# Gated delta-rule decoder layer: norm sums on column tiles, an unmasked copy of k*k by ScalarE, and the seam between groups laid over the end of the group before

## The diff under test

Four parts. (1) The sums of squares: `ones` (128x32) is stationary and the squares stream, each sequence on a column tile of its own; the rows are copied out by ScalarE and two transposes bring them back to one column per sequence, a head later. (2) `kkm` is copied from PSUM by ScalarE without the mask; VectorE still masks `qkm`. (3) Layer norm, turning, gate matmuls and gate functions of the next group stand between the last value heads' work, in buffers of their own (in `gam`), with an early load of x (`xin`); the copy in `xg` for the residual is loaded later. The gate matmuls use an fp32 copy `xT` in place of the two parts `xh`, `xl`; the last turn back uses banks 6 and 7. (4) The first loads of phase D are issued before the last group's store; its scores `T.sc` become one buffer in PSUM bank 3, and the sum over heads goes to the upper half of bank 2.

```diff
 # ScalarE
+                def copies(kh, n):
+                    act.wait_ge(a_kk, n + 1)
+                    nc.scalar.copy(kkm[:, bass.ds(kh, 1)]..., banks(4, 2, GB, 2, P)[:, :, 1, :]).then_inc(a_ev, 1)
+                    act.wait_ge(a_nmm, 2 * n + 3)
+                    nc.scalar.copy(nsq, bank(6)[:, 0:2 * P]).then_inc(a_ev, 1)
...
                         silu(k0 + 2 * j + i, i)
                         round_qk(k0 + 2 * j + i + 3, 1 - i, j + 1 + i)
                         conv0(2 * j + i + 2, i, k0 + 2 * j + i + 2)
+                        copies(2 * j + i, k0 + 2 * j + i)
...
                     unit(NU - 1, ...)
+                if not final:
+                    turned(g + 1)            # xT and xh, two copies each
                 round_out(n0 + NU - 2, 0, NU // 2 - 1)
                 squares(n0 + NU - 1)
                 round_out(n0 + NU - 1, 1, NU // 2 - 1)
+                if not final:
+                    gate_logs(g + 1)
 # VectorE
                 def masked(kh, n):
-                    dve.wait_ge(a_kk, n + 1)
+                    dve.wait_ge(a_ev, 2 * n + 2)
-                    nc.vector.tensor_tensor(kkm..., kk[:, :, 1, :], before..., ALU.mult).then_inc(a_mask, 1)
                     nc.vector.tensor_tensor(qkm..., kk[:, :, 0, :], upto..., ALU.mult).then_inc(a_mask, 1)
...
                         taps(2 * j + i + 1, 1 - i, k0 + 2 * j + i + 1)
+                        norms(2 * j + i - 1, k0 + 2 * j + i - 1)
                         split_qk(k0 + 2 * j + i + 3, 1 - i)
                         masked(2 * j + i, k0 + 2 * j + i)
...
+                if not final:
+                    ln_stats(g + 1, range(2, GB)); ln_means(g + 1)
                 w_half(n0 + NU - 1, 1)
+                    ln_apply(g + 1)
                 onorm(n0 + NU - 2); w_last(n0 + NU - 1, 1); gated(n0 + NU - 2, 0, NU // 2 - 1)
+                    ln_low(g + 1)
                 onorm(n0 + NU - 1); gated(n0 + NU - 1, 1, NU // 2 - 1)
+                    gate_sum(g + 1)
                 nc.vector.tensor_copy(xg_flat, banks(0, 2)).then_inc(c_back, 1)
+                    gate_decay(g + 1); gate_beta(g + 1)
-                nc.vector.tensor_copy(xg_flat, banks(4, 2)).then_inc(group_open, 1)
+                nc.vector.tensor_copy(xg_flat, banks(6, 2)).then_inc(group_open, 1)
 # TensorE
-                    for b in range(GB):
-                        for s in range(2):
-                            c = 2 * b + s
-                            ins = nc.tensor.matmul(bank(6)[:, c:c + 1], sq[:, b, s, :], ones[:, 0:1], start=True, stop=True)
+                def sums(n):
+                    pe.wait_ge(a_sq, n + 1)
+                    pe.wait_ge(a_ev, 2 * n + 1)
+                    for b in range(GB):
+                        ins = nc.tensor.matmul(bank(6)[b * SB:(b + 1) * SB, 0:2 * P], ones[:, 0:SB],
+                                               sq[:, b, :, :].rearrange("p s t -> p (s t)"), start=True, stop=True)
+                def norm_rows(n):
+                    pe.wait_ge(a_ev, 2 * n + 3)
+                    for q in range(2):
+                        ins = nc.tensor.transpose(bank(7)[:, q * P:(q + 1) * P], nsq[:, q * P:(q + 1) * P], ident[:, :])
...
                         project(i, k0 + 2 * j + i + 2)
+                        norm_rows(k0 + 2 * j + i - 1)
                         products(k0 + 2 * j + i)
+                        sums(k0 + 2 * j + i)
...
                 unit(last, 1, later2=False)
+                if not final:
+                    turn(g + 1)
                 step_a(last + 1, 0, this=False); gtrans(last - 1); outputs(last, 1); wout(last - 2); wout(last - 1)
+                if not final:
+                    gate_rows(g + 1)
                 gtrans(last); wout(last)
 # SyncE
                 for u in range(NU - 4, NU):
                     load_out(u, u % 2)
                     load_gate(u % 2, u // 2)
+                    if u == NU - 4 and not final:
+                        load_x(xin, g + 1, ld_x)
+                if final:
+                    phase_d_sync_early(...)
                 sp.wait_ge(group_open, g + 2)
                 # the store of the group to x1_dram
 # phase D
-    T.sc = c.take(2, XH, XH)
+    T.sc = ps[:, 3, 0:D].rearrange("p (h g) -> p h g", h=XH)
...
             pe.wait_ge(T.s_p2, t)
+            pe.wait_ge(T.s_v, t + 2 if live(T, s, 1, whole) else T.NB)
-                    ins = nc.tensor.matmul(ps[:, 3, k * P:(k + 1) * P], ...)
+                    ins = nc.tensor.matmul(ps[:, 2, D + k * P:D + (k + 1) * P], ...)
...
+                if m == 2:
+                    if live(T, s, -1, whole):
+                        pe.wait_ge(T.s_aT, t)
```

More of the change, by code:

```diff
@@ L120, in decoder_layer @@
         convb_raw, o = view(o, P)
[L121 to L129, removed]
+        spare = gam[:, 0:8].rearrange("p h b t -> p (h b t)")
+        xin = spare[:, 0:GB * D].rearrange("p (b d) -> p b d", b=GB)
+        xn = spare[:, GB * D:2 * GB * D].rearrange("p (b d) -> p b d", b=GB)
+        xT = spare[:, 2 * GB * D:3 * GB * D].rearrange("p (k n) -> p k n", k=DK)
+        ab_e, ab_y, ab_a, ab_l = [spare[:, 3 * GB * D + i * GB * HV:3 * GB * D + (i + 1) * GB * HV]
+                                  .rearrange("p (b n) -> p b n", b=GB) for i in range(4)]
+        gm = [view(0, 8, P)[0], view(3200, 8, P)[0]]
         qk_acc, o = view(0, 2, 2, TOK)
@@ L171, in bank @@
             return v
+        TURN = (2, 4)
+        ABP = bank(5)[:, 0:GB * 2 * HV].rearrange("p (b n) -> p b n", b=GB)
         def banks(i, n, *dims):
@@ L222, in decoder_layer @@
         a_sq = sem("a_sq")
+        a_ev = sem("a_ev")
         a_kk = sem("a_kk")
@@ L296, in _, with load_x, group @@
                 sp.dma_start(dst, src).then_inc(ld_small, 16)
+            def load_x(dst, g, landed):
+                sp.dma_start(dst[:, :, :], x[bass.ds(g * GB, GB)].rearrange("b p d -> p b d")).then_inc(landed, 16)
+            load_x(xin, 0, ld_x)
             qk_src = W_qkv.rearrange("(k p) n -> p k n", p=P)
             z_src = W_z.rearrange("(k p) n -> p k n", p=P)
-            with sp.Fori(0, NG) as g:
+            def group(g, final):
                 sp.wait_ge(group_open, g + 1)
@@ L363, in _ @@
                     load_gate(u % 2, u // 2)
+                    if u == NU - 4 and not final:
+                        load_x(xin, g + 1, ld_x)
+                if final:
+                    phase_d_sync_early(nc, sp, DV, x1_dram, ctx_in, Wq, Wk, Wv, Wo, bq, bk, bv, bo, w1, w2)
                 sp.wait_ge(group_open, g + 2)
                 sp.dma_start(x1_dram[bass.ds(g * GB, GB)].rearrange("b p d -> p b d"), x1s[:, :, :]).then_inc(st_x1, 16)
+            with sp.Fori(0, NG - 1) as g:
+                group(g, False)
+            group(NG - 1, True)
             sp.wait_ge(st_x1, 16 * (NG + 1))
-            phase_d_sync(nc, sp, DV, x1_dram, ctx_in, Wq, Wk, Wv, Wo, bq, bk, bv, bo, w1, w2, out)
+            phase_d_sync(nc, sp, DV, x1_dram, ctx_in)
         def substitute(eng, g):
@@ L403, in _, with ln_root @@
                                pattern=[[-1, P]], channel_multiplier=1).then_inc(masks, 1)
-            with pool.Fori(0, NG) as g:
+            def ln_root(g):
                 pool.wait_ge(ln_mv, GB * (g + 1))
@@ L504, in _ @@
                 low_parts(n0 + NU - 1, 1)
+            ln_root(0)
+            with pool.Fori(0, NG - 1) as g:
+                group(g, False)
+            group(NG - 1, True)
             phase_d_pool(nc, pool, DV, mhalf)
@@ L530, in _, with group @@
                 nc.scalar.activation(ab_l, ab_a, ACT.Ln, bias=1.0).then_inc(ab_act, 1)
-                nc.scalar.activation(ab_e, abp[:, :, 0:HV], ACT.Exp, scale=-1.0).then_inc(ab_act, 1)
+                nc.scalar.activation(ab_e, ABP[:, :, 0:HV], ACT.Exp, scale=-1.0).then_inc(ab_act, 1)
+            def group(g, final):
                 def round_qk(n, i, j):
@@ L587, in _ @@
                 conv0(KH - 2, 0, k0 + KH - 2)
+                copies(KH - 4, k0 + KH - 4)
                 silu(k0 + KH - 3, 1)
                 conv0(KH - 1, 1, k0 + KH - 1)
+                copies(KH - 3, k0 + KH - 3)
                 for i in range(2):
                     silu(k0 + KH - 2 + i, i)
+                    copies(KH - 2 + i, k0 + KH - 2 + i)
                 round_vz(ld_wv, v_proj, v_hi, g * NU, 0, 0, 0)
@@ L682, in _ @@
                 round_out(n0 + NU - 1, 1, NU // 2 - 1)
+                if not final:
+                    gate_logs(g + 1)
+            turned(0)
+            gate_logs(0)
+            with act.Fori(0, NG - 1) as g:
+                group(g, False)
+            group(NG - 1, True)
             phase_d_act(nc, act, DV, out)
@@ L699, in _, with ln_stats, ln_means @@
             nc.vector.tensor_scalar(decay_rows[:, 0, :], decay_rows[:, 0, :], -1.0, None, ALU.mult).then_inc(setup_v, 1)
-            with dve.Fori(0, NG) as g:
-                dve.wait_ge(ld_x, 16 * (g + 1))
-                for b in range(GB):
```

(110 more changed lines are left out.)

103 lines of the change are left out of this document (63 added, 40 removed).

## The computation

```python
mixed = silu(causal_conv1d(layernorm(x) @ W_qkv, conv_w) + conv_b)   # 16 q heads, 16 k heads, 32 v heads, each 128 wide
beta = sigmoid(xn @ W_b);  g = -exp(A_log) * softplus(xn @ W_a + dt_bias)
q = l2norm(q) / sqrt(128);  k = l2norm(k)                            # x * rsqrt(sum(x*x) + 1e-6)
# per step: S = S*exp(g_t); delta = b_t*(v_t - k_t S); S = S + k_t^T delta; o_t = q_t S
x = x + (rmsnorm(o) * gamma * sigmoid(xn @ W_z)) @ W_out
x = x + xattn(layernorm(x), ctx)      # 16x16 scores per token
x = x + ffn(layernorm(x))             # bitlinear, gelu, bitlinear
```

## The kernel as it stood

| | before |
|---|---|
| median of 3 runs | 2647.0 us (2646.78 to 2656.1) |
| the profiled execution, its own time | 2641.9 us |
| its span in the trace | 2640.2 us |
| PE, PEld busy | 2281.2 us (86%), 1708.4 us (65%) |
| DVE, ACT, POOL busy | 1994.1 us (76%), 1396.1 us (53%), 1156.2 us (44%) |
| mean granted TensorE clock | 0.926 of full speed |
| chain that ended last, by engine | PE 77%, DVE 8%, issue 5%, POOL 4%, ACT 3%, DMA 2% |

### Profiler output for the unedited kernel

The page is one execution under the profiler, slowest core; times in us unless marked ns, Lnnn a source line. Parts: engine busy times, 40 slices in busy tenths (PEclk is TensorE's granted clock), DMA queues, the critical chain, the costliest instruction groups (busy, mean ns, idle before and its releaser), DMA issues.

```text
span 2640.2 us, 54501 instructions
## 1 busy us (share of the span) xinstructions
PE 2281.2 (86%) x16140; PEld 1708.4 (65%) x16157; DVE 1994.1 (76%) x2915; ACT 1396.1 (53%) x2917; POOL 1156.2 (44%) x1220
## 2 busy tenths in 40 slices
PE   6988999958988999959898999679889999478886
PEld 3864777745855777637746777448547777366774
DVE  4987787826986788638886878359878877499996
ACT  3747555515746555426475555247465555136565
POOL 0440556521621555404504565306306555388871
PEclk9989999969989999869899999789899999689997
DMA  0105121110132212101051212101241111300000
GB/s 24 44 29 184 43 63 60 58 43 23 39 111 98 64 56 64 49 25 40 22 189 44 64 57 62 49 16 40 79 137 51 61 62 52 101 21 23 26 15 15
DMA packets 168164, 151.87 MB, mean 58 GB/s; under 512 B 13584, under 2 KB 143184, under 8 KB 168080
## 3 DMA queue, kind: packets, MB, share of 16 engines
q1 hardware_dynamic: 165776, 148.69, 18.1%
q10 hardware_dynamic: 2304, 2.10, 0.2%
HBM read 112.98 MB, written 37.75 MB: 57 GB/s over the span
## 4 chain that ended last, share of the span: by engine, by line
PE 77%; DVE 8%; issue 5%; POOL 4%; ACT 3%; DMA 2%; SPq 1%; DVEq 0%; ACTq 0%; POOLq 0%
PE ps L983 13%; PE ps L1059 8%; PE ps L1071 8%; PE ps L1128 8%; PE ps L1115 6%; PE ps L1107 5%; PE ps L1085 5%; PE ps L999 5%; PE ps L975 4%; PE ps L1007 4%; PE ps L1121 3%; PE ps L1792 2%; PE ps L1080 2%; PE ps L964 1%; POOL qkm L1415 1%
## 5 line engine op out<-in xcount | busy, mean ns | idle before, releaser
L429 POOL TENSOR_TENSOR diag<-gam,kkm x224 | 163.1, 728 | 371.7 <-DVE kkm L766 323.6
L853 DVE SCALAR_TENSOR_TENSOR arena<-ps,convwb,arena 128x508 f32<-128x508 f32 (+2 forms) x384 | 284.1, 740 | 36.9 <-DVE arena L853 17.1
L482 POOL TENSOR_TENSOR gl<-arena,gh 128x512 fp32r<-128x512 f32 x128 | 163.3, 1276 | 268.9 <-ACT gh L654 268.9
L756 DVE SCALAR_TENSOR_TENSOR arena<-ps,convwb,arena 128x508 f32<-128x508 f32 (+2 forms) x384 | 255.7, 735 | 11.0 <-issue 9.2
L983 PE MATMUL ps<-xh,wh 128*128 128x512 f32 x512 | 222.1, 434 | 42.3 <-DVE arena L853 24.0
L654 ACT CAST gh<-arena 128x512 fp32r<-128x512 f32 x128 | 79.2, 619 | 328.1 <-DVE arena L889 328.1
L416 POOL TENSOR_TENSOR wl<-w_raw,wh 128x256 fp32r<-128x256 f32 x128 | 95.1, 743 | 309.5 <-ACT wh L543 309.5
L1071 PE MATMUL ps<-arena 32*32 32x224 f32 (+3 forms) x4096 | 218.8, 313 | 0.0
L983 PE MATMUL ps<-xl,wh 128*128 128x512 f32 x512 | 204.1, 399 | 0.0
L983 PE MATMUL ps<-xh,wl 128*128 128x512 f32 x512 | 202.1, 395 | 0.0
L877 DVE TENSOR_TENSOR arena<-arena,ps 32x512 f32<-32x512 f32 x128 | 88.9, 694 | 149.4 <-PE ps L1085 149.3
(11 more groups left out here) (238 smaller groups left out, 5827.5 us busy)
## 6 DMA issues: line engine op xcount, KB each, us to landing
w_raw<-in_L_attn_W_qkv SPq DMA_DIRECT2D x256, 128.0 KB, 2.4
zs_scratch<-diag SPq DMA_DIRECT2D x64, 512.0 KB, 2.9
arena<-zs_scratch SPq DMA_DIRECT2D x128, 256.0 KB, 2.8
wo<-in_L_attn_W_out SPq DMA_DIRECT2D x128, 128.0 KB, 2.1
diag<-in_L_attn_W_z SPq DMA_DIRECT2D x64, 128.0 KB, 2.6
w_raw<-in_L_attn_W_z SPq DMA_DIRECT2D x32, 128.0 KB, 2.4
zw<-in_L_attn_W_z SPq DMA_DIRECT2D x32, 128.0 KB, 2.3
arena<-in_x SPq DMA_DIRECT2D x4, 512.0 KB, 3.7
```

The lines of the kernel that those rows point to most:

```text
L756: nc.vector.scalar_tensor_tensor(acc, bank(2 * i + part, GB, P)[:, :, 0:P - tap], convwb[:, tap, bass.ds(kh + part * KH, 1)], acc, ALU.mul ...
L853: nc.vector.scalar_tensor_tensor(acc, bank(2, GB, P)[:, :, 0:P - tap], convwb[:, tap, bass.ds(2 * kh + h + 2 * KH, 1)], acc, ALU.mult, ALU ...
```

## Measured

The edit saved 4.8% of the run time.

| | before | after |
|---|---|---|
| median | 2649.2 us (2646.8 to 2656.1, 4 runs) | 2521.7 us (2519.3 to 2532.1, 4 runs) |
| ratio | | 0.9522, 95% interval 0.9488 to 0.9556 |
| span of the profiled execution | 2640.2 us | 2530.4 us |
| PE, PEld busy | 2281.2, 1708.4 us | 2215.0, 1589.5 us |
| DVE, ACT, POOL busy | 1994.1, 1396.1, 1156.2 us | 1935.1, 1448.4, 1112.4 us |

The kernel is 127.5 us faster by the medians. The stages do not place the other 18 us of the difference between the medians.

The account below looks back on a forecast made before the run. A chain of TensorE work with holes at seams and phase D's entry, none in the key stage: 75 + 5 + 2 + 20 + 30 - 4 = 128 us, from 2647 to about 2520 us, 2485 to 2565 in 8 of 10 cases.

Parts of the forecast that it names:

- The seam: Between groups: 30.8 us serial chain moved ahead of the group's end, 6 us given back, 25 gained at each of three seams, 75.
- a higher clock: At the seams: perhaps 5 us more because TensorE idles less and its clock falls less.
- The entry of the last stage: Phase D, last store to VectorE's first work on loaded data, 21.7 us: loads issued early save some 20 us.
- the single score buffer: Phase D: with new waits, a risk costing 8 us in each of 16 tiles; part of the rival.
- The key rounds: Key stage: round from 6.29 to 5.8 us, sums from 1.68 to about 0.45; 30 us in 64 rounds, less 4.
- The rival: Column tiles run serially (rounds lose 27 us), phase D tiles dearer, seam saves nothing: about 2660 us; slower given 0.02.

## Afterwards

### Why the prediction came out right, and where its steps missed

The forecast was 2520 us (2485 to 2565), and 2521.7 was measured. That the sum was right is in part luck, as misses of opposite sign met: against the forecast of each term the traces show 15 us less at the seams and 3 less at the last stage's entry, 9 more in the key stages, 18 more in the last stage's tiles, which had no term, and 29 less around the value heads, which had none either. Together these make 110 us by the traces; the medians say 127.5, and the 18 us between the two are not placed.

**Main cause.** The largest part of the gain, 65 us net in the traces, comes from three holes closed between groups, and the rest in nearly equal parts, 35 and 34 us, from a shorter key-head round and from the last stage; 29 us were lost around the value heads. As that loss comes with the key-head parts, these are worth little in this trace (35 less 29); by the ratios to the kernel before, 0.9617 without them and 0.9522 with them, they are worth 25 us. The pause from a group's last copy to the next group's first decay matmul went from 31.8 to 2.9 us, 86.7 us in three seams. With all but the key-head parts of the change in place, the kernel was 102.4 us faster than before; with the key-head parts alone, 31.5 us.

**The seam: held, at 65 us for a forecast of 80.** The prediction took 30.8 us away three times and gave 6 back each time for work moved ahead of the group's end, 75 us. The traces show 86.7 less 13.8 for longer tails, 73; with the key heads of before in the changed kernel the tails cost more, 22, and the seams gave about 55 net. What was counted on top, 5 us by a higher clock, did not come: the stage from the first decay matmul to the first product became 7.7 us longer in four groups. The granted clock in the decay matmuls of the later groups was 0.92 to 0.94 after and 0.93 to 0.95 before: the shorter pause did not raise it there. Around the seam behind group 2 the clock did stand at its lower level (0.5) for 17 us (1103.3 to 1120.3) where it had stood there for 41 (1128.6 to 1169.5), but most of that time was the pause itself. What the traces show in the longer stage is a load that did not move: the first projection weights of a group are still fetched after the store of the group before has landed. ScalarE, whose cast of them stands ahead of its exponentials, waited 13.4, 13.4 and 12.0 us for them at the three seams, and its first exponential came 6.0 to 7.2 us after the first decay matmul where it had come 3.6 to 3.9 us after it. The decay matmuls of these three groups took 7.6 us longer in all. This places the loss, but no run fetched the weights earlier, so it is argued and not shown that the load is its cause.

**The entry of the last stage: held.** 20 us were forecast for loads issued ahead of the last store; from the last copy to the first large product 60.4 us became 43.7, 16.7 gained. Of these, 2.5 belong to the scores: with the scores in PSUM alone the same stretch took 57.9 us. The rest was read from the traces and not run alone.

**The last stage's tiles: missed, 18 us.** The prediction named the single score buffer only as a risk. In fact a tile fell from 17.95 to 16.74 us. Two passes of VectorE over 128x256 scores, with both inputs in SBUF, had taken 1609 and 917 ns beside GpSimd's 4.5 us products; with the scores in PSUM they take 432 ns. Moving the scores alone, in the kernel before, made the tile 16.77 us and the kernel 0.9880 of its time (0.9856 to 0.9903). In the kernel before, 29 of the 32 passes ran beside such a product and each ended 0.28 or 0.29 us after it, and the three beside none took 0.42 to 0.43 us. This was visible in advance: when two operations of one size and kind have means of 1609 and 917 ns, at least one of them is likely to be waiting for something. The Trainium skill, page "SBUF — State Buffer", section "Summary: rules for kernel authors", says that of a VectorE operation with two SBUF inputs and a GpSimd operation that reads SBUF the second to issue stands still until the first is done. The trace agrees: the pass at 2488.78 us ended 0.27 us after the GpSimd operation that had begun before it, and took 1.18 us where it takes 0.43 with the scores in PSUM.

**The key rounds: the size was close, the bound was another.** Forecast were 5.8 us a round, by ScalarE's and TensorE's work, with the four sums at 0.45 us; measured were 5.69, with the sums at 0.61 to 0.64, and 35.1 us gained in the stage where 26 were forecast. With the old sums put back into the changed kernel the round was 6.29 us again and the time 2557.5, though the unmasked copy stayed: TensorE's sums are the gain. What sets the 5.69 us is not shown, as no engine is busy all through a round. But GpSimd was left out of the list of engines. Its head (four block products and one power) takes 6.13 us, more than the new round, so it trails and ends the stage; without its three waits for its own last block the kernel took 2502.3 us in place of 2521.7, and the key stages 15.6 us less in all. Busy time hid this: 31.69 us in eight rounds is 3.96 a head, but the pauses between its dependent operations, 0.29 us before three of the blocks, 0.35 ahead of the power and 0.79 behind it, count too: with four blocks of 0.73 us and a power of 1.01 they make 5.9 us.

**The value heads: missed, 21 us the other way (8 more ahead of them).** In the profiled execution three of four value stages took 276 to 279 us in place of 270.7 with the same instructions. The windows view of the changed kernel, then of the kernel before:

```profile
798.30:1076.80 278.50, 274.13 (x2590) 209.43 (x2589) 215.29 (x339) 147.27 (x452) 152.66 (x179) 0.96 0.19 56
```

```profile
1398.70:1669.40 270.70, 266.36 (x2590) 203.91 (x2589) 214.64 (x337) 147.64 (x453) 152.87 (x179) 0.99 0.18 56
```

Counts are equal, and VectorE and ScalarE as busy; the granted clock is 0.96 where it was 0.99: 20.5 us at the lower level (0.5) from 4.6 us into the stage. In the 20 to 22 us ahead of the stage TensorE had two longer pauses, of 2.6 to 2.7 and 6.0 us in the kernel before and of 3.9 to 4.3 and 5.6 to 6.0 us in the kernel after. This is not the seam's doing: with the key heads of before and the new seam all four value stages took 270.7 to 270.8 us. It came with the key-head parts (two of four stages with these alone). Nor is it the sums on column tiles: with the old sums put back and only ScalarE's unmasked copy of k*k left of these parts, three of four stages took 273 to 279 us, one of them:

```profile
1372.80:1651.40 278.60, 274.23 (x2590) 209.56 (x2589) 215.32 (x339) 147.21 (x453) 152.62 (x179) 0.96 0.19 56
```

So it goes with that copy: with the data it leaves unmasked, or with the timing that it changes. k*k multiplied by ones in the kernel before, the same instructions on unmasked data, lost no time (ratio 1.0002, 0.9988 to 1.0015), though one of its four stages took 273.2 us. Over the traces of all eight kernels, 15 stages had a first pause of 3.9 us or more, and 11 of them took 271.4 to 278.6 us; 17 had one of 2.5 to 2.7 us, and of these only the one with 273.2 us took more than 270.9. This speaks for the timing, but no run changed the pause alone, and the cause stays open.

**The rival.** The way to the other side that the prediction gave, the column tiles one after another and dearer tiles of the last stage, did not happen, and its sum does not come out: 8 us in each of 16 tiles are 128 us, and with 27 us for the rounds some 2780 to 2800 us, not 2660, which fits 8 us over all tiles together.

### What to carry to other kernels

Read the long serial stretches of the chain of waits first; moving them into the idle time ahead gave most here, and a quarter to over a third of it came back in longer stretches around the seam (21.5 of 86.7 us in the kernel after, 32.3 of 86.9 with the key heads of before). Look at every load that still waits for the store at the seam, not only at the one that the chain showed before. Before an engine is relieved, work out for every other engine the length of its dependent sequence per round, pauses included, not its busy time: that is what will bound next. When one operation's mean differs between two places with the same shape, look for what runs beside it.

### What the runs showed of the hardware

- Four fp32 matmuls of 256 columns on four column tiles (128x32 stationary, other data streaming into each) took 0.61 to 0.64 us together, against 1.73 for four of the same columns over the full width: 2.8 times as fast. The Trainium skill, page "TensorE: Matmul & The Clock Gate", section "Why this matters for your kernels", says that small-M matmuls on distinct column groups run concurrently, 2.38 times as fast for three tiles; the trace agrees that they overlap, and shows no case of three.
- A VectorE pass of 128x256 with two SBUF inputs that began during a GpSimd product of 128x2048 ended 0.28 or 0.29 us after it, in 29 of 29 cases; alone it took 0.42 to 0.43 us.
- GpSimd's power of 128x1 in the last stage had a mean of 4050 ns beside VectorE's 4.43 us product of two SBUF inputs, 675 ns when only the scores, one input of that product, had moved to PSUM, and 571 ns in the kernel after.
- Where GpSimd waited for its own operation before, 0.29 us passed between operations of 0.73 us, and without the wait 0.08. The kernel without these 42 waits a group was 18 us faster by the ratios, of which the key stages show 15.6 in the traces.
